# The twelve normalised row tiles of the later batches: turned by VectorE's 32x32 turns and transfers through memory instead of by TensorE

### Which function is being tuned?

```python
x = x + jnp.tanh(g_xattn[0]) * _L0_xattn_ref(_layernorm(x, axis=-1), ctx_1024, ...)
x = x + jnp.tanh(g_ffn[0]) * _L0_ffn_ref(_layernorm(x, axis=-1), ...)
x = x + jnp.tanh(g_xattn[1]) * _L1_xattn_ref(_layernorm(x, axis=-1), ctx_1024, Wq, Wk, Wv, Wo, gq, gk)
x = x + jnp.tanh(g_ffn[1]) * _L1_ffn_ref(_layernorm(x, axis=-1), topk_idx, topk_weight, ...)

# _L1_xattn_ref
q = rmsnorm((hidden_states @ Wq).reshape(B, Sq, H, D), gq)
k = rmsnorm((encoder_hidden_states @ Wk).reshape(B, Skv, H, D), gk)
v = (encoder_hidden_states @ Wv).reshape(B, Skv, H, D)
attn = jax.nn.softmax(jnp.einsum('bqhd,bkhd->bhqk', q, k) / np.sqrt(D), axis=-1)
out = jnp.einsum('bhqk,bkhd->bqhd', attn, v).reshape(B, Sq, H * D) @ Wo
```

### What was edited?

The tile is still normalised by ScalarE, but later in the step and with its columns written in block order (`p r j c`). VectorE turns it in place in 32x32 blocks; SyncE stores it to a third plane of the memory tensor and loads it back in four transfers. In the next step ScalarE rounds hi out of SBUF and GpSimd, not VectorE, lowers lo. TensorE no longer turns it, and waits for the lo parts only where a batch's first query product is made (steps 16, 17 and 18, for 4, 8 and 12 tiles), not at the second output product of each step.

```diff
+LATE_NEEDED = {next(t for t, item in enumerate(ITEMS) if item[1] == b): NT * b for b in range(1, B)}
...
         def late_tile(part, t):
             b, i = LATE[t]
-            return xnT[part][:, b, :, i * P:(i + 1) * P]
+            return xnT[part][:, b, :, i * P:(i + 1) * P].rearrange("p j (r c) -> p j r c", c=QUAD)
+        def late_blocks(t):
+            return late_row(t).rearrange("p (r j c) -> p j r c", j=DT, c=QUAD)
...
+            def store_late(t):
+                if t not in LATE:
+                    return
+                n = t - LATE_HEAD
+                sp.wait_ge(late_turned, n + 1)
+                wait(sp, late_moved, 16 * NT * n)
+                sp.dma_start(turn_dram[2], late_row(t)).then_inc(late_stored, 16)
+            def load_late(t):
+                if t not in LATE:
+                    return
+                sp.wait_ge(late_stored, 16 * (t - LATE_HEAD + 1))
+                for c in range(NT):
+                    sp.dma_start(late_row(t)[c * QUAD:(c + 1) * QUAD, :].rearrange("a (r m) -> a r m", r=NT),
+                                 turn_dram[2].rearrange("(r a) (c m) -> c a r m", r=NT, c=NT)[c]).then_inc(late_moved, 16)
...
                     key_weights(SET[t] + 1)
+                store_late(t)
                 store_pair(t - 1)
+                load_late(t)
                 load_pair(t - 1)
...
# TensorE
-                    if t in LATE and i == 1:
-                        pe.wait_ge(late_lo, t - LATE_HEAD + 1)
...
+                        if t in LATE_NEEDED:
+                            pe.wait_ge(late_lo, LATE_NEEDED[t])
                         need(pe, kv_first, 1, t, 1)
...
-                def late_turn():
-                    if t not in LATE:
-                        return
-                    pe.wait_ge(late_normed, t - LATE_HEAD + 1)
-                    need(pe, w_added, 4, w, 0)
-                    for j in range(DT):
-                        last = pe.transpose(w_bank[1][:, j * P:(j + 1) * P], late_row(t)[:, j * P:(j + 1) * P], ident[:])
-                    last.then_inc(late_turned, 1)
...
                     key_value(0, (1,))
-                    late_turn()
                     key_value(1)
...
# ScalarE
-                    wait(act, late_turned, t - LATE_HEAD - 1)
-                    nc.scalar.activation(late_row(t), x_sb[:, b, i, :], ACT.Identity, bias=ln_shift[:, b, i:i + 1],
+                    wait(act, late_lo, t - LATE_HEAD - 1)
+                    row = x_sb[:, b, i, :].rearrange("p (j r c) -> p j r c", j=DT, c=QUAD)
+                    nc.scalar.activation(late_blocks(t), row, ACT.Identity, bias=ln_shift[:, b, i:i + 1],
                                          scale=rstd[:, b, i:i + 1]).then_inc(late_normed, 1)
-                def late_copy():
-                    if t not in LATE:
-                        return
-                    act.wait_ge(late_turned, t - LATE_HEAD + 1)
-                    copy_hi(late_tile(0, t), w_bank[1][:].rearrange("p (j q) -> p j q", j=4)).then_inc(late_hi, 1)
+                def late_copy(v):
+                    if v not in LATE:
+                        return
+                    act.wait_ge(late_moved, 16 * NT * (v - LATE_HEAD + 1))
+                    copy_hi(late_tile(0, v), late_blocks(v)).then_inc(late_hi, 1)
...
-                late_norm()
                 moved_hi(w)
...
                 first_rows()
-                late_copy()
+                late_copy(t - 1)
+                late_norm()
                 softmax(0)
...
# VectorE, after shift(0), shift(1)
-                def late_lower():
-                    if t not in LATE:
-                        return
-                    dve.wait_ge(late_hi, t - LATE_HEAD + 1)
-                    lower(late_tile(1, t), w_bank[1][:].rearrange("p (j q) -> p j q", j=4),
-                          f32(late_tile(0, t))).then_inc(late_lo, 1)
+                def late_turn():
+                    if t not in LATE:
+                        return
+                    dve.wait_ge(late_normed, t - LATE_HEAD + 1)
+                    nc.vector.transpose(late_row(t), late_row(t)).then_inc(late_turned, 1)
...
# GpSimd
+                def late_lower(v):
+                    if v not in LATE:
+                        return
+                    pool.wait_ge(late_hi, v - LATE_HEAD + 1)
+                    lower(late_tile(1, v), late_blocks(v), f32(late_tile(0, v))).then_inc(late_lo, 1)
...
                 gate_up_lo()
+                late_lower(t - 1)
                 scale_keys()
```

More of the change, by code:

```diff
@@ L375, in flamingo_kernel @@
             sem("p_quads"), sem("p_stored"), sem("p_moved"), sem("pair_hi"), sem("pair_lo"))
-        late_normed, late_turned, late_hi, late_lo = (
-            sem("late_normed"), sem("late_turned"), sem("late_hi"), sem("late_lo"))
+        late_normed, late_turned, late_stored, late_moved, late_hi, late_lo = (
+            sem("late_normed"), sem("late_turned"), sem("late_stored"), sem("late_moved"), sem("late_hi"),
+            sem("late_lo"))
         pv_mm, o_hi, o_lo, w_mm, w_added = sem("pv_mm"), sem("o_hi"), sem("o_lo"), sem("w_mm"), sem("w_added")
@@ L486, in store_pair @@
                 wait(sp, p_moved, 16 * NT * MOVES[u])
-                sp.dma_start(turn_dram.rearrange("i p m -> p i m"), prob_pair).then_inc(p_stored, 16)
+                sp.dma_start(turn_dram[0:2].rearrange("i p m -> p i m"), prob_pair).then_inc(p_stored, 16)
             def load_pair(u):
@@ L495, in load_pair @@
                     sp.dma_start(prob[c * QUAD:(c + 1) * QUAD, 0:2, :].rearrange("a i (r m) -> a (i r) m", r=NT),
-                                 turn_dram.rearrange("i (r a) (c m) -> c a (i r) m", r=NT, c=NT)[c]).then_inc(p_moved, 16)
+                                 turn_dram[0:2].rearrange("i (r a) (c m) -> c a (i r) m", r=NT, c=NT)[c]).then_inc(p_moved, 16)
+            def store_late(t):
[12 more added lines that the diff above has]
+                                 turn_dram[2].rearrange("(r a) (c m) -> c a r m", r=NT, c=NT)[c]).then_inc(late_moved, 16)
             def expert(b):
@@ L1798, in step @@
                 shift(1)
-                late_lower()
+                late_turn()
                 if t == T0 - 2:
@@ L2204 @@
     x0 = nc.dram_tensor("x0", (S, D), F32, kind="Internal").ap()
-    turn = nc.dram_tensor("turn", (2, P, S), F32, kind="Internal").ap()
+    turn = nc.dram_tensor("turn", (3, P, S), F32, kind="Internal").ap()
     flamingo_kernel(nc, *args, x0, rows, y, turn, out)
```

### Where does the old version spend its time?

One profiled execution on the slowest core, in us unless ns is written; L12 is line 12 of the kernel. 1 busy time (PEld: TensorE's weight loads), 2 busy tenths in 40 slices (PEclk: granted clock), 3 DMA queues, 4 the chain that ended last, 5 costly groups with the idle time before them and its releaser, 6 DMA issues.

```text
span 1433.6 us, 23497 instructions
## 1 busy us (share of the span) xinstructions
PE 1405.0 (98%) x7862; PEld 1202.0 (84%) x7862; DVE 1104.6 (77%) x2072; ACT 980.1 (68%) x2196; POOL 918.7 (64%) x729
## 2 busy tenths in 40 slices
PE   8899999999999999999999999999999999999998
PEld 6778788888887888888888888888888888777886
DVE  7888778878778777777777777776767677788777
ACT  7863478888776676767676766767676766666764
POOL 4886567777765675757575756566666656786651
PEclk9999999999999999999999999999999999999999
DMA  9420023343334343433434343433434343453322
GB/s 331 162 67 16 23 74 109 120 125 111 103 111 159 107 140 116 139 121 134 137 118 142 115 140 120 135 128 126 136 119 144 112 138 103 126 147 98 96 65 88
DMA packets 93574, 172.09 MB, mean 120 GB/s; under 512 B 7632, under 2 KB 36304, under 8 KB 93456
## 3 DMA queue, kind: packets, MB, share of 16 engines
q1 hardware_dynamic: 89696, 158.27, 33.6%
q0 software_dynamic: 3760, 12.32, 3.1%
HBM read 141.47 MB, written 29.10 MB: 119 GB/s over the span
## 4 chain that ended last, share of the span: by engine, by line
PE 76%; DVE 3%; POOL 2%; ACT 2%; DMA 1%; issue 1%; SPq 0%; ACTq 0%; POOLq 0%
PE j_bank L575 9%; PE j_bank L577 9%; PE j_bank L576 9%; PE w_bank L575 8%; PE w_bank L577 8%; PE w_bank L576 8%; PE t_bank L654 5%; PE s_bank L575 4%; PE s_bank L577 3%; PE s_bank L576 3%; PE t_bank L610 2%; PE t_bank L575 1%; PE t_bank L576 1%; PE t_bank L577 1%; PE w_bank L760 1%
## 5 line engine op out<-in xcount | busy, mean ns | idle before, releaser
L1033 ACT ACTIVATE prob<-s_bank,neg_bias,q_scale 128x512 f32<-128x512 f32 x255 | 197.4, 776 | 129.3 <-DVE neg_bias L1546 129.3
L1386 DVE TENSOR_TENSOR probT_lo<-t_bank,probT_hi 128x512 fp32r<-128x512 f32 x204 | 140.5, 689 | 100.6 <-ACT probT_hi L991 100.5
L1608 DVE SCALAR_TENSOR_TENSOR x_sb<-w_bank,inv_sum,x_sb 128x512 f32<-128x512 f32 x254 | 186.7, 745 | 4.1 <-PE w_bank L577 3.9
L1525 DVE TENSOR_REDUCE neg_max<-s_bank 128x1 f32<-128x512 f32 x255 | 168.5, 682 | 0.9 <-PE s_bank L577 0.9
L1944 POOL TENSOR_TENSOR xnT_lo<-xnT_raw,xnT_hi 128x512 fp32r<-128x512 f32 (+2 forms) x47 | 126.4, 2690 | 61.6 <-ACT xnT_hi L991 61.6
L1984 POOL TENSOR_TENSOR q_scale<-q_ss,minus_half 128x4 f32<-128x4 f32 x64 | 66.1, 1032 | 143.6 <-DVE q_ss L1538 143.6
L575 PE MATMUL j_bank<-wkv_lo,cT_hi 128*128 128x256 f32 x512 | 145.5, 284 | 0.0
L577 PE MATMUL j_bank<-wkv_hi,cT_lo 128*128 128x256 f32 x512 | 144.5, 282 | 0.0
L576 PE MATMUL j_bank<-wkv_hi,cT_hi 128*128 128x256 f32 x512 | 144.5, 282 | 0.0
L1944 POOL TENSOR_TENSOR cT_round<-cT_raw,x_round 128x1408 fp32r<-128x1408 f32 (+1 forms) x31 | 104.3, 3366 | 58.9 <-ACT x_round L991 58.9
L991 ACT CAST probT_hi<-t_bank 128x512 fp32r<-128x512 f32 x204 | 119.6, 587 | 9.0 <-PE t_bank L654 6.8
(11 more groups left out here) (311 smaller groups left out, 4520.7 us busy)
## 6 DMA issues: line engine op xcount, KB each, us to landing
stage<-w SPq DMA_DIRECT2D x96, 256.0 KB, 3.8
xnT_raw<-w_gu SPq DMA_DIRECT2D x31, 704.0 KB, 4.0
cT_raw<-w_gu SPq DMA_DIRECT2D x31, 704.0 KB, 4.5
turn<-prob SPq DMA_DIRECT2D x28, 512.0 KB, 2.9
prob<-turn SPq DMA_DIRECT2D x112, 128.0 KB, 2.8
xnT_raw<-w_dn SPq DMA_DIRECT2D x16, 768.0 KB, 4.4
cT_raw<-w_dn SPq DMA_DIRECT2D x15, 768.0 KB, 4.7
planes<-bits SPq DMA_DIRECT2D x16, 512.0 KB, 5.1
```

What stands on the lines that cost most here:

```text
L1033: nc.scalar.activation(dst, src, ACT.Exp, bias=neg_bias[:, u % 2, i:i + 1], scale=q_scale[:, u % 2, i:i + 1], accum_out=row_sum[:, u % 2, ...
L1386: return nc.vector.tensor_tensor(dst, src, hi, ALU.subtract)
L1525: nc.vector.tensor_reduce(neg_max[:, u % 2, i:i + 1], score_bank(t, i)[:], AX_X, ALU.max, negate=True).then_inc(own_max, 1)
L1608: nc.vector.scalar_tensor_tensor(out=here, in0=w_bank[0][:] if packed else out_bank(t, i)[:], scalar=inv_sum[:, w % 2, i:i + 1], in1=here, ...
```

### How fast was the old version?

| what | value |
|---|---|
| time, median of 3 runs | 1438.3 us (1435.74 to 1438.96) |
| profiled execution, its own time | 1435.39 us |
| its span | 1433.6 us |
| busy: TensorE, VectorE, ScalarE, GpSimd | 1405.0, 1104.6, 980.1, 918.7 us |
| TensorE's busy share | 98% |
| stretch 208 to 373 us (most of steps 4 to 15): TensorE busy | 165.00 of 165.00 us |
| same stretch: VectorE, ScalarE, GpSimd busy | 133.11, 133.19, 122.23 us |
| same stretch: transfers' busy share, granted TensorE clock | 0.38, 1.00 |

### Faster or slower?

The edit hardly moved the run time (-0.26%).

The changed kernel takes 1433.9 us (median of 8 runs, 1430.38 to 1434.93), the one before on the same chips 1437.97 us (8 runs, 1435.69 to 1439.0). The ratio is 0.9974 with a 95% interval of 0.9965 to 0.9984: 0.26% faster, about 4 us.

The account below looks back on a forecast made before the run. The prediction took TensorE, never resting in steps 4 to 15, as the bound: 1438.3 us less 5.2 for the removed transposes plus 0.7 given back through later pair loads makes 1433.8 us, range 1430.5 to 1438.5.

Parts of the forecast that it names:

- Four transposes cost 0.43 us a step, 5.2 us in all, not the 0.60 of their group: TensorE, steps 4 to 15: removing four transposes a step frees 0.43 us, not 0.60; 5.2 us over 12 steps.
- ScalarE's, VectorE's and GpSimd's new work fits into gaps: ScalarE's normalisation fits 26.3 us of gaps, GpSimd's subtraction 19.3 us over 12 steps; VectorE trades a subtraction for a similar-sized turn.
- Moving the normalisation behind the pair's rounding lets ScalarE take up the pair about 0.8 us sooner: ScalarE, before the pair: with normalisation no longer ahead, it can start about 0.8 us sooner, if the data is there.
- The tile's transfers make the pair's data a few tenths late and give back 0.5 to 1 us: Pair's memory round trip, sharing queues: loads land a few tenths later, some steps give back 0.5 to 1 us in all.
- The strongest way to the other side: Tile's loads delay pair's store and loads over 1.5 us; costs 12 us against 5.2: 1445 us; slower by over 0.2%: 0.13.

### Why the prediction's time was right, and which of its steps was not

The change took the turning of twelve 128x512 tiles, one in each of twelve steps, off TensorE, and the kernel went from 1437.97 to 1433.9 us, ratio 0.9974 (0.9965 to 0.9984). The prediction said 1433.8 us. The main cause of the measured gain: TensorE's issue sets the length of the steps in which the tiles are prepared, and four transposes cost it 0.45 us in each. In the same steps TensorE also needs the pair: two probability tiles that were turned through memory before the change too, of which ScalarE rounds a hi part and GpSimd then makes a lo part.

- **Four transposes cost 0.43 us a step, 5.2 us in all, not the 0.60 of their group.** Right. The steps that kept the gain went from 16.15 to 15.70 us. With each tile turned twice in the old kernel, steps grew by 0.42 us and the kernel took 1442.93 us against 1437.46. The estimate came from the distance between starts in the timeline; a group's length counts the tail of the last transpose, under which the next matmul already runs (the group started at 308.21 and is 0.60 us long, the next matmul started at 308.56).
- **ScalarE's, VectorE's and GpSimd's new work fits into gaps.** Right: gaps of 26.3 us (ScalarE) and 19.3 us (GpSimd) over the twelve steps fell to 14.4 and 5.7 us, VectorE's busy time went from 155.9 to 155.5 us, and with all of that work kept but the tile's transfers left out, eleven steps of twelve lasted 15.7 us.
- **Moving the normalisation behind the pair's rounding lets ScalarE take up the pair about 0.8 us sooner.** Right, and weightier than it was written: with the normalisation alone put back to the start of the step, TensorE waited about 0.33 us for the pair's lo part in every step, the kernel took 1437.36 us against 1437.46 for the kernel before (ratio 0.9990 to 1.0009), and the twelve steps were 0.9 us shorter than before the change instead of 3.4. Without this move the transposes' removal is worth nothing that the whole times can show. The lo part had 0.15 us to spare before the change, and TensorE came 0.45 us sooner after it.
- **The tile's transfers make the pair's data a few tenths late and give back 0.5 to 1 us.** This is the step that missed. In the profiled execution 2.0 us of 5.4 went back, nearly all of it in four of twelve steps: in these ScalarE waited 0.59 to 0.88 us for the pair's data, and the step came out 0.34 to 0.67 us longer than 15.7 us; in the eight others it waited at most 0.34 us and TensorE did not wait, though one of them came out 0.1 us longer. But set against the kernel before, the data was hardly later: the pair's last load landed 7.6 us after its store was issued, against 7.5, in the median, and over 8.0 us after it in four steps of twelve in both kernels. What had changed was the room. Before, ScalarE came for the data after 8.4 us; now a landing later than about 7.8 us made TensorE wait. The prediction priced an average delay, and what counts is how many single landings are late. The tile's loads have a part in it: with the four loads left out and the store kept, the twelve steps took 188.83 us instead of 190.44, and in two of the four lost steps one issue of the pair's loads took 1.29 and 1.37 us, where without the tile's loads none took over 0.66. In the two other lost steps no issue took over 0.46 us, and the last load landed 3.6 and 3.9 us after its issue; landings as slow (up to 3.9 us) are in the kernel before too.
- **The strongest way to the other side, 1.5 us of delay in every step, 1445 us**, did not come about: no step lost more than 0.67 us, and seven lost nothing. It also had the tile's loads hold up the pair's store, which is issued ahead of them (343.49 and 343.92 us in one step).

That the sum came out within 0.1 us of the median owes something to chance. With the 5.4 and 2.0 us of the profiled execution in place of its 5.2 and 0.7, taken from the 1438.3 us that the prediction started from, it would have been 1434.9 us. By the twelve steps alone the profiled execution gained 3.4 us, while the medians, whose interval allows 2.3 to 5.0 us, say 4.1.

What is left open is why single loads of the pair land 3.5 to 4.0 us after their issue instead of 2.7. At one place it comes back in every kernel: of the pair that step 9 takes up, the last load landed 3.9 us after its issue in the kernel before, 3.9 in the changed one, and 3.5 to 3.7 in all four experiments, with the tile's transfers or without. Also open is whether the tile's loads, issued behind the pair's, would give back the 1.6 us; that was not tried, as the weights' loads, for which ScalarE already waited 5.2 us, would then come later.

The Trainium skill, page "VectorE: DVE Perf Modes", section "The three transpose paths", says that a VectorE turn leaves a 4 by 4 grid of 32x32 blocks turned one by one, and not a turned 128x128 tile. This kernel agrees: besides the turn of 703 ns it needs a store and four loads to exchange the blocks. By the table of the same page's "Rules for kernel authors", a 128x128 turn belongs on TensorE if its output may go to PSUM; here, with TensorE at 98% and the others at 65 to 77%, the measurement goes the other way by 4 us, and decides.

### What carries over to other kernels?

Where an engine is busy all the time, price what leaves it by the distance between starts in the timeline, not by the duration of its group (here 0.43 against 0.60 us, and 0.45 measured). Then list the operands that the engine picks up with little slack: it will come for each of them sooner by just what was freed, and whatever stands ahead of their producers (here a normalisation of 0.84 us) has to move too, or the gain becomes a wait. Transfers that were in the kernel already are judged again too, by their latest landings against the new slack and not by their mean: here landings that came no later than before were enough to lose part of the gain.

### What was not expected of the hardware?

The transfers were busy only 49% of the twelve steps, and the median landing of the pair's 128 KB loads did not change (2.8 us before, 2.7 after); what changed were single issues on SyncE, two of 48 with 1.37 and 1.29 us instead of at most 0.66, when 256 KB in four loads had been issued just ahead. With the normalisation put back to the start of the step, which keeps the tile's loads, one of 48 took 1.26 us. The slowest landings, 3.5 to 4.0 us, came with the tile's transfers and without them. The tile's store of 256 KB landed in 2.0 us after its issue, its loads of 64 KB in 2.5 us in the median and up to 3.5. The Trainium skill, page "DMA: Bandwidth & Descriptors", section "Anatomy of one DMA — SWDGE (gpsimd) path", puts a transfer at about 2.0 us plus its bytes over 436 GB/s; by that the store would be an estimated 2.6 us and each load 2.2. That fit is for transfers issued by GpSimd and these are SyncE's: the measured store is shorter, the loads are longer, and the measurements stand.
